# Product-key memory attention: keys of a head on alternate partition halves by chunk, query on both halves, three dense heads in every tile

## The edit

Three dense heads are now in every tile, so that 160 instead of 176 pairs of tile and head are gathered. The keys of a head lie on partitions 0 to 63 for chunks 0 and 2 of 512 and on 64 to 127 for chunks 1 and 3, instead of one half for each head. Each slot computes its query by itself, twice, onto both halves, in the step "keys"; one 128-column copy a slot replaces one 512-column copy a tile.

```diff
-LONG = 8
+LONG = 16
...
-    keys = sb("keys", [P, HEADS // 2, N], F32, c)
+    keys = sb("keys", [P, HEADS, N // 2], F32, c)
...
-    wq = sb("wq", [D, HEADS * D], F32, c)
+    wq = sb("wq", [D, HEADS, 2, D], F32, c)
...
-    qt = [sb(f"qt{k}", [P, CH], F32, c) for k in range(2)]
+    qh = [sb(f"qh{k}", [P, P], F32, c) for k in range(2)]
...
-            elif step == "query":
-                t, v = at[0], plan.narrow[here]
-                bank = narrow(v)
-                for m in range(4):
-                    last = nc.tensor.matmul(bank[:, m * P:(m + 1) * P], wq[:, m * P:(m + 1) * P], tokens(t),
-                                            start=True, stop=True)
-                last.then_inc(s_tp, 1)
...
                 bank = narrow(v)
+                nc.tensor.matmul(bank[:, P:2 * P], wq[:, hd, :, :].rearrange("d k e -> d (k e)"),
+                                 tokens(t), start=True, stop=True)
...
-                        last = nc.tensor.matmul(S[:, o:o + k1 - k0], q, keys[side(hd), hd // 2, k0:k1], start=True, stop=True,
-                                                skip_group_check=True)
+                        both, k = side(k0 // CH), k0 // (2 * CH) * CH
+                        last = nc.tensor.matmul(S[:, o:o + k1 - k0], qh[n % 2][both, :], keys[both, hd, k:k + k1 - k0],
+                                                start=True, stop=True, skip_group_check=True)
...
-                nc.scalar.activation(keys[side(hd), hd // 2, tb * P:(tb + 1) * P], tp[v % 2][0:D, 0:P], ACT.Copy
-                                     ).then_inc(s_tpc, 1)
+                if n >= 2:
+                    act.wait_ge(s_wide, plan.wide["scores", n - 2] + -(-extent(slots[n - 2][0]) // 8))
+                nc.scalar.activation(qh[n % 2][:, :], tp[v % 2][:, P:2 * P], ACT.Copy, scale=float(D) ** -0.5)
+                k = tb // 8 * CH + tb % 4 * P
+                nc.scalar.activation(keys[side(tb // 4), hd, k:k + P], tp[v % 2][0:D, 0:P], ACT.Copy).then_inc(s_tpc, 1)
```

More of the change, by code:

```diff
@@ L1031, in __init__ @@
                 nw += 1
-            elif step[0] in ("similar", "turned", "query"):
+            elif step[0] in ("similar", "turned"):
                 self.narrow[step] = nn
-                nn += 2 if step[0] != "query" else 1
+                nn += 2
             elif step[0] in ("keys", "joined", "projected"):
@@ L1094, in steps @@
                     beside[start + k * (end + 1 - start) // len(todo)].append(step)
-            beside[max(t * HEADS - 2, -1)].append(("query", t))
         out = list(beside[-1])
@@ L1257, in memory @@
                   vals[:, :, :, :].rearrange("p t a d -> p t (a d)")],
-                 qt[0][:, 0:P], qt[1][:, 0:4 * D].rearrange("p (u d) -> p u d", d=D), obT[0:D, :]],
+                 qh[0][:, :], grown[1][:, 0:4 * D].rearrange("p (u d) -> p u d", d=D), obT[0:D, :]],
             (S, tp[0], tp[1], mix),
@@ L1266, in memory @@
     pkd, pwd = (flat[:, k * 1024:(k + 1) * 1024].rearrange("p (m d) -> p m d", d=D) for k in range(2))
-    loads = [(pkd, A["pk_keysT"]), (pwd, A["Wq_pkT"]), (wq[:, :], A["L1_ffn_Wq"]),
+    loads = [(pkd, A["pk_keysT"]), (pwd, A["Wq_pkT"]), *((wq[:, :, k, :], A["L1_ffn_Wq"].rearrange("d (h e) -> d h e", e=D)) for k in range(2)),
              (wo[:, :, :], A["L1_ffn_Wo"].rearrange("(a p) d -> p a d", p=P))]
@@ L1300, in memory, with side @@
                    sq=sqs, tp=tp, pairs=(0,))
-    def side(hd):
-        return slice(hd % 2 * D, hd % 2 * D + D)
+    def side(chunk):
+        return slice(chunk % 2 * D, chunk % 2 * D + D)
     def tokens(t):
@@ L1423, in tensor_program @@
                 width = extent(t) * P
-                pe.wait_ge(s_tpc, plan.narrow["query", t] + 1)
                 pe.wait_ge(s_tpc, plan.narrow["keys", n] + 1)
-                q = qt[t % 2][side(hd), hd // 2 * P:(hd // 2 + 1) * P]
                 for u in range(-(-width // (2 * CH))):
@@ L1493, in scalar_program @@
                     nc.scalar.activation(sims[k][:, :], tp[(v + k) % 2][:, :], ACT.Copy).then_inc(s_tpc, 1)
[L1494 to L1499, removed]
             elif step == "weigh":
```

## What the kernel has to compute

```python
def _L1_ffn_ref(x, Wq_pk, pk_keys, Wq, keys_table, values_table, Wo):   # x: 2 x 2048 x 64
    q = (x @ Wq).reshape(b, n, HEADS, DIM) * DIM ** (-0.5)
    kv_scores, indices = _pk(x, Wq_pk, pk_keys)   # softmax weights and rows of the 16 best of 64*64 keys
    ind = indices + offsets[None, None, :, None]  # a table of 4096 rows for each head
    k = jnp.einsum('bnhk,bnhkd->bnhd', kv_scores, keys_table[ind])
    v = jnp.einsum('bnhk,bnhkd->bnhd', kv_scores, values_table[ind])
    sim = jnp.where(causal, jnp.einsum('bihd,bjhd->bhij', q, k), neg)
    out = jnp.einsum('bhij,bjhd->bhid', jax.nn.softmax(sim, axis=-1), v)
    return out.transpose(0, 2, 1, 3).reshape(b, n, HEADS * DIM) @ Wo
```

## Baseline

| | us |
|---|---|
| time, median of 3 | 4682.51 (4664.13 to 4700.24) |
| profiled execution, its time and span | 4684.17, 4682.4 |
| busy in the span: PE, DVE, ACT, POOL | 3715.0, 3213.6, 2402.0, 2889.3 |
| busy in 1600 to 1800 (short tiles): PE, DVE, ACT, POOL | 172.43, 162.34, 120.32, 151.52 |
| busy in 2200 to 2400 (long tiles): PE, DVE, ACT, POOL | 171.34, 147.83, 118.88, 152.45 |
| one DVE pass over the ranks of a dense head (L1720), mean | 2.276 |
| 128x512 f32 copy from PSUM by ACT (L1573), mean of all forms | 0.532 |

### Its profile

The page is one execution under the profiler, slowest core; times in us unless marked ns, Lnnn a source line. Parts: engine busy times, 40 slices in busy tenths (PEclk is TensorE's granted clock), DMA queues, the critical chain, the costliest instruction groups (busy, mean ns, idle before and its releaser), DMA issues.

```text
span 4682.4 us, 69648 instructions
## 1 busy us (share of the span) xinstructions
PE 3715.0 (79%) x21804; PEld 2751.2 (59%) x21804; DVE 3213.6 (69%) x10433; ACT 2402.0 (51%) x6353; POOL 2889.3 (62%) x2938
## 2 busy tenths in 40 slices
PE   3996345567878888888888897778888888889899
PEld 1775324445555666666666665555566666666667
DVE  4556134478878887777777777887788877777642
ACT  2444121145455565655565665555566655556564
POOL 2000223346677777777777776777777777777771
PEclk9998667788889998888888999888899888888885
DMA  3000110123444444433433433444444343333430
GB/s 37 0 0 0 36 17 5 28 79 107 114 112 113 112 112 92 93 87 84 88 89 84 88 91 105 115 109 110 112 112 105 93 93 84 88 84 84 89 81 15
DMA packets 243435, 368.68 MB, mean 79 GB/s; under 512 B 61968, under 2 KB 162960, under 8 KB 242960
## 3 DMA queue, kind: packets, MB, share of 16 engines
q0 software_dynamic: 93184, 187.88, 21.5%
q1 hardware_dynamic: 149904, 176.61, 12.2%
HBM read 358.97 MB, written 5.31 MB: 78 GB/s over the span
## 4 chain that ended last, share of the span: by engine, by line
POOL 27%; PE 19%; DVE 16%; issue 11%; ACT 6%; DMA 0%; ACTq 0%; POOLq 0%; SPq 0%; DVEq 0%
POOL rowbuf L1321 27%; DVE acc L1766 5%; PE dense L1403 4%; ACT rowbuf L1543 4%; PE mix L1460 4%; PE S L1434 3%; DVE grown L1759 3%; DVE nearest L1720 2%; PE S L1384 1%; DVE found L1717 1%; PE S L1386 1%; PE S L1388 1%; PE tp L1452 1%; PE S L1387 1%; PE tp L1353 1%
## 5 line engine op out<-in xcount | busy, mean ns | idle before, releaser
L1321 POOL DMA_INDIRECT rowbuf<-in_memory,row x2816 | 2753.0, 978 | 1042.4 <-issue 852.5
L1543 ACT ACTIVATE rowbuf<-rowbuf,mixw 128x128 f32<-128x128 f32 x2816 | 858.5, 392 | 132.8 <-DMA rowbuf<-in_memory,row 131.1
L1403 PE MATMUL dense<-xn,grown 128*128 128x128 f32 x5120 | 816.7, 305 | 135.3 <-DVE grown L1759 133.9
L1759 DVE SCALAR_TENSOR_TENSOR grown<-S,grown 128x384 f32<-128x384 f32 (+1 forms) x768 | 456.0, 594 | 639.4 <-ACT grown L1524 638.5
L1403 PEld LDWEIGHTS dense<-xn,grown 128*128 128x128 f32 x5120 | 734.8, 215 | 203.2 <-DVE grown L1759 125.1
L1434 PE MATMUL S<-keys,qt 64*128 64x512 f32 (+3 forms) x1280 | 630.2, 618 | 189.3 <-DVE grown L1759 186.4
L1524 ACT ACTIVATE grown<-S 128x384 f32<-128x384 f32 (+1 forms) x768 | 395.7, 520 | 716.9 <-PE S L1388 716.2
L1460 PE MATMUL mix<-vals,probT 128*128 128x64 f32 x4352 | 605.7, 290 | 113.9 <-ACT probT L1573 113.4
L1766 DVE TENSOR_REDUCE acc<-rowbuf 128x128 f32<-128x2048 f32 x176 | 644.9, 3664 | 39.9 <-ACT rowbuf L1543 39.3
L1460 PEld LDWEIGHTS mix<-vals,probT 128*128 128x128 f32 x4352 | 565.2, 205 | 176.6 <-ACT probT L1573 176.6
L1434 PEld LDWEIGHTS S<-keys,qt 64*128 64x128 f32 x1280 | 239.9, 208 | 490.2 <-issue 299.2
(11 more groups left out here) (298 smaller groups left out, 4969.3 us busy)
## 6 DMA issues: line engine op xcount, KB each, us to landing
xn<-in_memory SPq DMA_DIRECT2D x256, 384.0 KB
xn<-in_memory SPq DMA_DIRECT2D x128, 512.0 KB
rowbuf<-in_memory,row POOLq DMA_INDIRECT x2816
slots_in<-xT SPq DMA_DIRECT2D x2, 640.0 KB, 10.2
xe<-slots_in SPq DMA_DIRECT2D x2, 640.0 KB, 4.9
slots_out<-ye SPq DMA_DIRECT2D x8, 160.0 KB, 1.8
w<-in_L_ffn_w SPq DMA_DIRECT2D x2, 512.0 KB, 6.3
out<-h SPq DMA_DIRECT2D x32, 32.0 KB
```

What stands on the lines that cost most here:

```text
L1321: pool.indirect_dma_start(rowbuf[g % RING][:, m, :], None, A["memory"], bass.IndirectOffsetOnAxis(ap=row[t % 3][:, hd, m:m + 1], axis=0)). ...
L1403: last = nc.tensor.matmul(dense[:, i * W:(i + 1) * W], grown[u % 2][:, (m * ND + i) * P:(m * ND + i + 1) * P], table(n)[:, i, j % (2 * UJ) ...
L1543: last = nc.scalar.activation(rows, rows, ACT.Copy, scale=mixw[t % 3][:, hd, m:m + 1])
L1759: nc.vector.scalar_tensor_tensor(to, S[:, b:b + wide], TOPK + 0.5, to, ALU.is_gt, ALU.mult).then_inc(s_widec, 1)
```

## A guess before measuring

Gathers were taken to bound long tiles, at 123 us with six gathered heads and 102 with five. With the rest needing 115 us, 16 long tiles save 7 to 8 us each, 120 us, giving 4560 us (4430 to 4670).

## On the chip

The edit cost 2.6% of the run time.

The changed kernel takes 4805.41 us (median of 4, 4797.58 to 4811.28) against 4677.02 for the kernel before: a ratio of 1.0264, interval 1.0237 to 1.0291. It is slower, where faster was forecast.

A forecast was written before the change was run, and what follows sets the result against it.

The forecast's parts named there:

- gathers bound the long tiles before: Long tiles: GpSimd issues a gather every 1.28 us; six gathered heads take 123 us, five 102.
- the rest needed about 114 us: Long tiles: ScalarE waits 56 of 800 us for gathered rows, so the rest of the chain alone needs about 114 us.
- the third head's addition to these 114 us: Long tiles: added work on VectorE, TensorE and ScalarE brings a tile from about 114 us to 115.
- VectorE +5: Long tiles: more masks and a pass over ranks, less a sum, add about 5 us to VectorE's 91 busy.
- TensorE even: Long tiles: table passes (+8.5 us) and some 6 us of spreading are offset by 8 to 16 us from overlapped scores.
- the overlap: Scores on TensorE: two chunks on different halves may run side by side, 1.98 us becoming about 1, 8 to 16 a tile.
- ScalarE slightly more: Long tiles: ScalarE adds eight query copies, less the scaling of one head; no time was given.
- The strongest way to the other side: Long tiles: twice as many units handed between engines in ordered lists, no score overlap, 128 us a tile, 4765 us; slower 0.11.
- short tiles unchanged: Short tiles: they stay bound by their gathers, with little slack, 10 us in 600.

The follow-up runs named there:

- the halves alone: The changed kernel with two dense heads in long tiles as before, keeping keys on alternate halves and a query in every slot: 4691.79 us, ratio 0.9997.

## Review

### Why the prediction was wrong

The prediction was 4560 us (4430 to 4670), faster; the kernel took 4805.

**The main cause of the outcome: the third dense head in the long tiles.** With it alone, keys and query as before, the kernel took 4835.5 us (ratio 1.0308). Three heads of 128 columns leave room for one row in the 512 columns of a unit, two heads for two, so a long tile goes through 32 handovers from TensorE to ScalarE to VectorE and back instead of 16. What that can cost was measured with two dense heads, the gathers cut to 13 of 16 rows in long tiles and the work the same: 4507.9 us with 16 units in a long tile and 4748.6 with 32, which is 241 us, 0.94 us for each of the 256 units added. A long tile went from 113.3 to 130.2 us; three dense heads alone gave 132.3, the changed kernel 131.3. That the changed kernel loses its time to the same handovers is in part argued: of those 16.9 us a tile 12.1 came with a granted clock of 0.84 for 0.94, and the clock of the changed kernel's long tiles is 0.96.

**Right: gathers bound the long tiles before, and the rest needed about 114 us.** That was taken from ScalarE's waits for gathered rows, 56 of 800 us. With 13 of 16 rows fetched a long tile took 113.3.

**The step that failed: the third head's addition to these 114 us, put at about 1.** It was summed as busy time engine by engine: VectorE +5, TensorE even after the overlap of the scores, ScalarE slightly more. The tile grew by 18.0 us over what the rest alone takes with two dense heads (131.3 for 113.3). About 10.5 of them are waits of TensorE for VectorE, for masks and for emptied scores, which the sum had at nothing: 100.0 of 800 us after the change, 16.4 a tile, and 36.3 of 700 us with fewer gathers and 16 units, 5.9 a tile. The other 7.3 are TensorE's busy time, 111.1 for 103.8, which the sum had even: the table's products take 28.5 us a tile for 19.7, the spreads 27.2 for 18.4 and the query 3.9 for 1.6, while the scores take 18.1 for 26.1 (these overlap in part).

The sum of busy times did not give the tile. VectorE's rose by only 2.8 us (93.3 to 96.1). With three dense heads and the keys and query as before, leaving out 60 of the 64 passes that the third head's table adds to a long tile freed 5.4 us of TensorE and shortened the tile by 2.2, the kernel by nothing (4834.6 for 4835.5 us). What the third head's work on VectorE and ScalarE (2.8 and 2.0 us a tile) costs apart from the handovers was not run.

**The strongest way to the other side was this one.** The prediction had it as twice as many units in ordered lists, with the scores not overlapping, 128 us a long tile and 4765 us in all, and gave slower a chance of 0.11. The mechanism was there, at 131 us and 4805, though the scores did overlap.

**Right in kind: the overlap.** Four score passes took 1.12 us for 1.98, and with the keys put back on one half per head the changed kernel took 4926 us, 121 more (109 by the ratios to the kernel before). But the query of every slot, two passes and a copy between the values and the next scores, cost 91 (4926 against 4835 with three dense heads alone); the prediction counted the copies as ScalarE's busy time and not as a link in each slot. The run does not separate the passes from the copy. Net 20 to 30 us with three dense heads, within what the intervals can tell, and nothing with two in the long tiles (ratio 0.9997), where the gathers set the pace.

**Wrong too: short tiles unchanged.** Six of them, from the end of tile 1 to the end of tile 7, took 621.6 us before (1277.4 to 1899.0) and 665.6 after (1273.7 to 1939.3), 658.1 with three dense heads alone and 637.4 with the halves alone. Together the short tiles carry 77.9 of the 126.8 us by which the profiled execution grew; the long ones carry 51.2. Of the 77.9, 37.7 lie in the last two short tiles ahead of each run of long ones: the lists now put 32 units into the slots of the tile just ahead of it, where they had 18, since the first long tile has twice as many. The third dense head alone cost these four tiles 44.0 us, the halves and the query alone took 7.1 off them. The other 40.2 lie in short tiles whose units are as before; there the halves and the query alone cost 35.6 and the third head alone 19.3. These shares are rough: one execution of each kernel was profiled, and a short tile with the same list took 112.3 us for 101.7 when only the long tiles' gathers were cut.

**Open:** how the 18 us of a changed long tile divide between the number of handovers and the third head's own work, and why twice the handovers brought TensorE's clock down with two dense heads (0.84 for 0.94) and not in the changed kernel (0.96). Whether the last two units of a slot are to blame, because they hold both halves of S, is not settled: with the units moved ahead of the keys the changed kernel took 5420 us, the scores no longer waited for masks, and other waits grew by more. The small units also load their tables in twice as many transfers, but no wait for those is among TensorE's longest.

### What to carry to other kernels

When the bound of a stage is loosened, the time that the rest needs has to be found by running it with the bound cut (here three of sixteen rows not fetched), and then again with the changed granularity; the sum of busy times said 115 us and the tile took 131. Before a part is added to a pipeline that shares a fixed buffer, count how often the buffer changes hands: one head more meant units of 384 columns for 512 and twice as many of them. And work taken off one engine in an ordered list can bring much less than its busy time: 11.0 us of TensorE's scores, taken out by the overlap, shortened the tile by 3.7.

### What the runs showed of the hardware that was not expected

TensorE's granted clock can fall behind a wait of less than 2 us, and then not only the wait is lost. In the kernel with two dense heads in long tiles, 13 of 16 rows fetched there and units of one row (256 columns), the timeline of a long tile (start, duration):

```profile
2553.25 0.27 PE L1391 MATMUL S<-part,sel 128*128 128x256 bf16 x1
2553.36 0.27 PE L1392 MATMUL S<-part,sel 128*128 128x256 bf16 x1
2555.38 4.63 PE L1438 MATMUL S<-keys,qt 64*128 64x512 f32 x8 [1.75 <-DVE grown L1763]
...
2560.99 0.42 PE L1388 MATMUL S<-part,sel 128*128 128x256 bf16 x1
2561.20 0.42 PE L1390 MATMUL S<-part,sel 128*128 128x256 bf16 x1
```

and the windows on both sides of the wait (length, busy times, granted clock, DMA share, GB/s):

```profile
2552.15:2553.60 1.45, 1.45 (x14) 1.13 (x11) 0.00 (x0) 1.45 (x7) 1.15 (x2) 1.00 0.16 45
2560.00:2563.50 3.50, 3.50 (x18) 3.00 (x18) 3.22 (x3) 0.58 (x2) 2.59 (x4) 0.50 0.32 56
```

The granted clock is 1.00 (2.4 GHz) ahead of the wait and 0.50 (1.2 GHz) in the stretch that begins 4.6 us after its end; a spread follows the one before after 0.11 us there and after 0.21 here. The Trainium skill, "TensorE: Matmul & The Clock Gate", section "Part 1: The HAM clock gate", describes a clock that is halved by idling and released by activity; these rows agree, with half the clock behind the wait. With units of two rows and the same passes on TensorE it was busy 103.8 us a long tile at a clock of 0.90 to 0.97, here 115.9 at 0.82 to 0.88. From 2100 to 2900 us the clock of this kernel stands at half for 246 us, and 25 of TensorE's 28 waits of over 1.5 us are followed by a fall. In the changed kernel it is 58 us in the same stretch, and 15 of 22 such waits are not followed by one, so a wait of this length does not always bring the clock down. The clock does not explain the change itself: the granted clock of the stretch from 2100 to 2900 us is 0.96 after it and was 0.90 before.
